# Reordering the last units of an image, softplus passes in PSUM and the place of silu in a pipelined convolution and scan kernel

**Profile.** One profiled execution on the slowest core, in us unless ns is written; L12 is line 12 of the kernel. 1 busy time (PEld: TensorE's weight loads), 2 busy tenths in 40 slices (PEclk: granted clock), 3 DMA queues, 4 the chain that ended last, 5 costly groups with the idle time before them and its releaser, 6 DMA issues. The chain is left out here.

```text
span 4033.0 us, 54359 instructions
## 1 busy us (share of the span) xinstructions
PE 3185.3 (79%) x13644; PEld 1617.1 (40%) x13644; DVE 3157.4 (78%) x3847; ACT 2699.4 (67%) x6662; POOL 3106.8 (77%) x1588
## 2 busy tenths in 40 slices
PE   6978787987878798787978878798887879878522
PEld 3544344443434444344444434444443444443210
DVE  1068788787878878787887878788787878878787
ACT  4467776766777676777767776676777767676532
POOL 0059688796978969697896969789696887969787
PEclk8998898998889898898989889899888989988765
DMA  1035455553545545454553545455354545535454
GB/s 43 1 111 201 149 183 169 173 201 134 194 156 188 188 157 197 138 194 158 192 198 139 202 137 198 158 189 206 133 203 141 189 163 190 205 119 203 152 185 165
DMA packets 187326, 665.46 MB, mean 165 GB/s; under 512 B 22736, under 2 KB 24672, under 8 KB 186976
## 3 DMA queue, kind: packets, MB, share of 16 engines
q1 hardware_dynamic: 186976, 661.47, 47.4%
HBM read 639.76 MB, written 21.63 MB: 164 GB/s over the span
## 5 line engine op out<-in xcount | busy, mean ns | idle before, releaser
L832 PE MATMUL pconv<-pad,diag 128*128 128x464 f16 (+11 forms) x9408 | 2118.8, 380 | 154.6 <-ACT sg L1049 69.5
L832 PEld LDWEIGHTS pconv<-pad,diag 128*128 128x128 f16 x9408 | 932.8, 100 | 1291.4 <-issue 386.5
L1431 POOL TENSOR_TENSOR y<-y,h 128x1024 f32<-128x1024 f32 (+1 forms) x544 | 1231.3, 2263 | 184.3 <-DVE h L598 180.1
L1249 ACT ACTIVATE slot_b<-delta,nega 128x512 f32<-128x512 f32 (+1 forms) x1280 | 808.7, 640 | 837.3 <-DVE slot_c L589 602.1
L1396 POOL TENSOR_TENSOR bx<-bb,u 128x1024 f32<-128x1024 f32 x512 | 1223.6, 2391 | 0.9 <-DMA bb<-bc_rows 0.8
L589 DVE TENSOR_TENSOR_SCAN slot_c<-slot_b,bx 128x512 f32<-128x512 f32 (+1 forms) x768 | 784.8, 1044 | 219.5 <-POOL bx L1396 118.9
L598 DVE TENSOR_TENSOR h<-slot_c,cb 128x512 f32<-128x512 f32 x1152 | 773.6, 673 | 0.0
L589 DVE TENSOR_TENSOR_SCAN slot_c<-slot_b,slot_c,bx 128x512 f32<-128x512 f32 x512 | 663.7, 1296 | 78.4 <-ACT slot_b L1249 17.5
L1135 ACT ACTIVATE diag<-id,chi 128x128 f16<-128x128 f16 x1568 | 499.4, 387 | 2.3 <-PE pconv L832 1.8
L1135 ACT ACTIVATE diag<-id,clo 128x128 f16<-128x128 f16 x1568 | 497.8, 387 | 0.0
L1366 POOL TENSOR_TENSOR delta<-delta,rs 128x512 f32<-128x512 f32 (+1 forms) x96 | 97.9, 1019 | 313.1 <-DVE rs L536 313.1
(11 more groups left out here) (177 smaller groups left out, 3437.2 us busy)
## 6 DMA issues: line engine op xcount, KB each, us to landing
bb<-bc_rows SPq DMA_DIRECT2D x592, 512.0 KB, 4.5
cb<-bc_rows SPq DMA_DIRECT2D x592, 512.0 KB, 4.3
xr<-in_x SPq DMA_DIRECT2D x16, 1024.0 KB, 7.0
out<-ob SPq DMA_DIRECT2D x16, 1024.0 KB
bc_rows<-rows SPq DMA_DIRECT2D x64, 64.0 KB, 3.4
w<-in_w SPq DMA_DIRECT2D x2, 256.0 KB
wc<-in_wc SPq DMA_DIRECT2D x2, 256.0 KB
bc_rows<-rows SPq DMA_DIRECT2D x16, 32.0 KB, 4.0
```

Of the source, the lines that this page charges most:

```text
L832: ins = nc.tensor.matmul(img(bank(pconv, k), W)[:, r0:r1, c0:c1], w, pad[:, t, part, 16 * k + r0 + dy:16 * k + r1 + dy, c0 + dx:c1 + dx], ...
L1249: ins = nc.scalar.activation(slot_b[:, o:o + w], delta[:, so + c:so + c + w], ACT.Exp, scale=nega[:, st, n0 + n:n0 + n + 1])
L1431: pool.tensor_tensor(yv, yv, src[:, 0] if len(src.shape) == 3 else src, ALU.add).then_inc(q_y.sem, 1)
```

**Timings so far.**

| | value |
|---|---|
| median time | 4012.74 us |
| profiled execution, time / span | 4034.78 / 4033.0 us |
| PE busy | 3185.3 us (79%) |
| VectorE (DVE) busy | 3157.4 us (78%) |
| GpSimd (POOL) busy | 3106.8 us (77%) |
| ScalarE (ACT) busy | 2699.4 us (67%) |
| TensorE's granted clock, mean | 0.882 of full |

**Task.**

```python
def layer0(v):                       # v: group-normalised image, 32 groups
    key = softmax(K_w @ v + K_b)     # 49 x 1024, over the pixels
    f = conv0(v @ key.T)             # 256 x 49
    f = conv1(relu(layernorm(f) * ln_w + ln_b))
    return depthwise_conv7x7(v, f)   # one filter for each image and channel

def ssm(x, xw, dtw, dtb, Al, Dv):    # x: 128 channels x L, 16 states
    dts, Bs, Cs = split(xw @ x)
    delta = softplus(dtw @ dts + dtb)
    h = scan(h * exp(delta * -exp(Al)) + delta * Bs * x)   # along L
    return layernorm(sum_n(h * Cs) + x * Dv)

def layer1(v):
    x, z = split(in_w @ v + in_b)
    f1 = c1(x); f2 = conv2s2(f1); f3 = conv2s2(f2)         # 1024, 256, 64 pixels
    y3 = ssm(f3) + flip(ssm(flip(f3)))
    y2 = ssm(f2) + flip(ssm(flip(f2))) + up2(y3)
    y1 = ssm(f1) + flip(ssm(flip(f1))) + up2(y2)
    return out_w @ (y1 * silu(z)) + out_b

x = x + layer0(groupnorm(x))
out = x + layer1(groupnorm(x))
```

**Change tried.**

1. In the last four units the root of image j's second norm and the norm itself come ahead of diagonal rows of image m; the projection to f goes from unit 36 to unit 35; the copies of f and both lower projections, with the first softplus chunk's two matmuls, go from the bridge into unit 36. Image m's fp16 copy `pad` and its low half are made one channel tile at a time, the second low half in the bridge. Fewer taps are in the bridge (7 in place of 8), and the fourth diagonal row is made in units 1 and 2.
2. For chunks 2 to 5, the full-length ones, softplus' q lies in the PSUM bank that held its argument, in place of `qs` in SBUF. `chunk` is split in `chunk_bc` and `chunk_dt`, `chunk_exp` gives up its copy of the rows to `chunk_rows`, and each step has its own place between the scans' halves.
3. The end of silu(z) goes from units 5 to 7 to units 2 to 4. The norms of the third and second level go from units 7 to 13 to units 4 to 10, and most steps of image m's filter one unit later.

```diff
-        es, qs, rs = (sb(n, [P, 2, HALF]) for n in ("es", "qs", "rs"))
+        es, rs = (sb(n, [P, 2, HALF]) for n in ("es", "rs"))
+        qs = sb("qs", [P, 2, L2])
+        def chunk_bank(c):
+            return bank(pm, 0 if c == 4 else 1)[:, 0:CHUNKS[c][1]]
+        def chunk_q(c):
+            return qs[:, c, 0:CHUNKS[c][1]] if c < 2 else chunk_bank(c)
...
-                nc.vector.scalar_tensor_tensor(er[:, k, 0:n], qs[:, k, 0:n], 1.0, es[:, k, 0:n], ALU.subtract,
+                nc.vector.scalar_tensor_tensor(er[:, k, 0:n], chunk_q(c), 1.0, es[:, k, 0:n], ALU.subtract,
...
-                nc.vector.tensor_tensor(er[:, k, 0:n], qs[:, k, 0:n], er[:, k, 0:n], ALU.subtract).then_inc(ch_sub.sem, 1)
+                rest = er[:, k, 0:n] if c < 2 else chunk_q(c)
+                nc.vector.tensor_tensor(rest, chunk_q(c), er[:, k, 0:n], ALU.subtract).then_inc(ch_sub.sem, 1)
...
-                nc.vector.tensor_tensor(er[:, k, 0:n], er[:, k, 0:n], es[:, k, 0:n], ALU.min).then_inc(ch_min.sem, 1)
+                nc.vector.tensor_tensor(er[:, k, 0:n], rest, es[:, k, 0:n], ALU.min).then_inc(ch_min.sem, 1)
...
             def bridge(i, j, m):
+                if m is not None:
+                    low_half(m, 1)
...
                 if k == PREP + 1:
                     if m is not None:
-                        low_half(m)
+                        low_half(m, 0)
```

TensorE, the bridge and the last units:

```diff
-                some(2, 3)
-                if j is not None:
-                    lower(j, 0)
-                some(3, 4)
-                if j is not None:
-                    lower(j, 1)
-                some(4, 5)
-                if j is not None:
-                    chunk(j, 0)
                 if i is not None:
                     norm_centre(i, 4)
                     norm_centre(i, 5)
...
+                if j is not None and k == PREP + 2:
+                    if i is not None:
+                        pe.wait_ge(n_o.sem, n_o.at(i, STEPS[4]))
+                    if m is not None:
+                        pe.wait_ge(a_w16.sem, a_w16.at(m, 1))
+                    project_f(j, 0)
+                    project_f(j, 1)
                 if k == PREP + 3:
+                    if m is not None:
+                        taps(m, BRIDGE_TAPS[0], BRIDGE_TAPS[1])
                     if j is not None:
...
+                        lower(j, 0)
                     if m is not None:
                         taps(m, BRIDGE_TAPS[1], BRIDGE_TAPS[2])
+                    if j is not None:
+                        lower(j, 1)
+                        chunk_bc(j, 0)
+                        chunk_dt(j, 0)
```

ScalarE, the last units (`tail` stands between the two parts of `row_parts` of a unit):

```diff
+            def tail(j, m, k):
+                if m is not None and k == PREP:
+                    prep(m, 0)
+                    make_row(m, 0, 0, KK)
+                if k == PREP + 1:
+                    if j is not None:
+                        b_normal(j)
+                    if m is not None:
+                        make_row(m, 0, KK)
+                if k == PREP + 2:
+                    if m is not None:
+                        prep(m, 1)
+                    if j is not None:
+                        copy_f(j, 0)
+                    if m is not None:
+                        make_row(m, 1, 0, 5)
+                if k == PREP + 3:
+                    if j is not None:
+                        copy_f(j, 1)
+                    if m is not None:
+                        make_row(m, 1, 5, 9)
+                    if j is not None:
+                        copy_f(j, 2)
+                    if m is not None:
+                        make_row(m, 1, 9)
...
-                if j is not None and k == PREP + 2:
-                    b1(j)
...
+                if j is not None and k == PREP + 1:
+                    b_root(j)
-                row_parts(j, m, k, 0)
+                row_parts(j, k, 0)
...
-                    if k == 5:
+                    if k == 2:
                         silu_exp(i)
-                    if k == 6:
+                    if k == 3:
                         silu_end(i)
```

The tables of units:

```diff
-BRIDGE_TAPS = (0, 1, 3, 3, 3, 3, 6, 8)
+BRIDGE_TAPS = (0, 1, 2, 5, 7)
...
-CHUNK_PE = {0: 3, 13: 4, 14: 5}
-ROWS_OUT = {0: 2, 1: 3, 14: 4, 15: 5}
-CHUNK_MID = {1: 2, 2: 3}
-CHUNK_FIRST = {14: 4, 15: 5}
-CHUNK_LAST = {1: 2, 2: 3, 15: 4, 16: 5}
+ROWS_OUT = {0: 2, 1: 3, 11: 4, 13: 5}
+CHUNK_EXP = {1: 3, 12: 4, 14: 5}
+CHUNK_FIRST = {(1, -4): 2, (2, -1): 3, (13, -1): 4, (15, -1): 5}
+CHUNK_LOG = {2: 3, 13: 4, 15: 5}
+CHUNK_LAST = {(1, -1): 2, (3, -4): 3, (14, -2): 4, (16, -2): 5}
+CHUNK_LOW = {1: 2, 3: 3, 14: 4, 16: 5}
...
+THIRD = {1: ((0, 3), (3, 7)), 2: ((7, 10), (10, 14))}
```

More of the change, by code:

```diff
@@ L463, in a_s0, with low_half @@
                 stats(m, sa, xr, a_stats)
[L465 to L470, removed]
+            def low_half(j, t):
+                dve.wait_ge(a_hi.sem, a_hi.at(j, t + 1))
+                inner = pad[:, t, :, 3:3 + H, 3:3 + W]
+                nc.vector.tensor_tensor(inner[:, 1], img(xh[:, t, :], W), inner[:, 0], ALU.subtract).then_inc(a_pad.sem, 1)
             def a_max_(j):
@@ L609, in products @@
                 for q, p in halves_of(k):
-                    if k in CHUNK_MID and (q, p) == halves_of(k)[2]:
-                        chunk_first(i, CHUNK_MID[k])
+                    at = k, halves_of(k).index((q, p)) - len(halves_of(k))
+                    if at in CHUNK_FIRST:
+                        chunk_first(i, CHUNK_FIRST[at])
+                    if at in CHUNK_LAST:
+                        chunk_last(i, CHUNK_LAST[at])
                     same = late is not None and q not in POOLED and banks(late[0])[late[1]] == banks(q)[p]
@@ L860, in lower, with chunk_bc @@
                 ins.then_inc(b_proj.sem, 1)
-            def chunk(i, c):
+            def chunk_bc(i, c):
                 s, n, fc, st = CHUNKS[c]
+                if c == 0:
+                    pe.wait_ge(b_f.sem, b_f.at(i, 3))
+                else:
+                    pe.wait_ge(ch_rows.sem, ch_rows.at(i, c))
                 if c == 2:
@@ L868, in chunk, with chunk_dt @@
                     pe.wait_ge(n_o.sem, n_o.at(i, STEPS[2]))
[L869 to L875, removed]
+                nc.tensor.matmul(bank(pm, 1 if c == 5 else 0)[0:2 * NS, 0:n], wbc[:, st, :], f[:, fc:fc + n], start=True, stop=True).then_inc(ch_bc.sem, 1)
+            def chunk_dt(i, c):
+                s, n, fc, st = CHUNKS[c]
+                if c == 1:
+                    pe.wait_ge(ch_pos.sem, ch_pos.at(i, 1))
+                if c == 3:
+                    pe.wait_ge(ch_min.sem, ch_min.at(i, 3))
+                if c in (4, 5):
+                    pe.wait_ge(ch_rows.sem, ch_rows.at(i, c + 1))
+                nc.tensor.matmul(chunk_bank(c), wdelta[:, st, :], f[:, fc:fc + n], start=True, stop=True).then_inc(ch_dt.sem, 1)
             def norm_centre(i, k):
@@ L940, in bridge @@
                 if j is not None:
-                    chunk(j, 1)
+                    chunk_bc(j, 1)
+                    chunk_dt(j, 1)
                 if i is not None:
@@ L944, in bridge @@
                     norm_spread(i, 5)
-                some(5, 6)
+                some(2, 3)
                 if j is not None:
@@ L950, in bridge @@
                     output(i, 1)
-                some(6, 7)
+                some(3, 4)
                 if j is not None:
[L953 to L958, removed]
+                    chunk_bc(j, 2)
+                    chunk_dt(j, 2)
+            pre = {10: lambda m: sums1(m, sa, bank(pm, 1), a_sums, a_stats),
+                   11: lambda m: sums2(m, sa, bank(pm, 1), a_sums, a_spread),
+                   16: a_key_, 17: lambda m: (a_turn(m, 0), a_turn(m, 1)), 18: lambda m: (a_turn(m, 2), a_turn(m, 3)),
+                   20: a_kt_, 21: a_fi_, 22: a_f2_, 23: a_sum3, 24: a_sum4, 26: a_wg_}
             def unit(i, j, m, k):
@@ L964, in unit @@
                     taps(j, lo, mid)
-                if m is not None and k == PREP + 2:
-                    taps(m, 0, BRIDGE_TAPS[1])
                 if i is not None:
[L968 to L971, removed]
+                    if k == 0:
+                        chunk_bc(i, 3)
+                    if k == 11:
+                        chunk_bc(i, 4)
                     if 2 <= k < 6:
@@ L976, in unit @@
                     taps(j, mid, some)
+                if i is not None and k == 1:
+                    chunk_dt(i, 3)
+                    flat_init(i)
                 if i is not None and 1 <= k < 5:
@@ L983, in unit @@
                         sums2(j, sg, pconv, b_sums, b_spread)
+                if j is not None and k == PREP + 2:
[5 more added lines that the diff above has]
+                    project_f(j, 1)
                 if k == PREP + 3:
+                    if m is not None:
+                        taps(m, BRIDGE_TAPS[0], BRIDGE_TAPS[1])
                     if j is not None:
[L986 to L991, removed]
+                        lower(j, 0)
                     if m is not None:
```

(107 more changed lines are left out.)

26 lines of the change are left out of this document (10 added, 16 removed).

**After the run.** New time over old: 0.9712, so faster.

The changed kernel took 3898.68 us (median of 4 executions, 3897.22 to 3909.78) against 4013.33 us for the kernel before in the same comparison: a ratio of 0.9712, 95% interval 0.9693 to 0.9732. It is faster by 115 us. The prediction was 3915 us.

The account below looks back on a forecast made before the run. No engine was taken to bound the whole pass; GpSimd nearly saturates full-length units, with VectorE close behind. Terms 5 + 2 + 1.5 = 8.5 us, kept as 6.5, over 15 passes give 4012.7 - 98 = 3915 us, range 3855 to 3985.

Parts of the forecast that it names:

- The bridge: Around the bridge, VectorE idles 8.38 us until the first chunk's q; 5 us of it expected back each pass.
- The norm comes 2 us earlier: Before the first q: the norm's root no longer waits for a unit of rows, bringing the norm forward about 2 us.
- The short form of softplus' passes: Softplus' first pass, operands in PSUM: 1.6 us saved for each of four slow passes an image, 6.5 us of VectorE.
- the addition of the terms: Whole pass: 5 + 2 + 1.5 = 8.5 us saved, of which 6.5 us kept.
- 2 us for softplus: Softplus' passes: only what GpSimd waits for counts; it waited 2.02 us there, so 2 us a pass.
- Silu: Silu's product, 2.40 us of GpSimd in a saturated stretch, meets holes in the second level: 1.5 us a pass counted.
- The discount of 2 us for new waits: Whole pass: later diagonal rows and taps, and the second low half in the bridge, cut 8.5 to 6.5 us.
- The way to the other side: First units: TensorE lacks weights, convolution ends late, each pass 2 us longer, about 4043 us; chance of slower 0.09.

Follow-up runs that it names:

- places alone: The changed kernel with q back in SBUF and the old order of the last units and bridge: 4113.12 us, ratio 1.0207 to the kernel before.

**Why the prediction came out in range, and where it was wrong.**

The kernel became faster by 115 us, to 3898.7 us where 3915 us was forecast. The main cause is the new order of the last four units and the bridge, called the new tail here. With the new tail alone on the kernel before, and 8 taps kept in the bridge, the time was 3923.1 us, a ratio of 0.9733 against 0.9712 for the whole change. The total was near; its split over the parts was not. Here q is the sum 1 + e whose logarithm softplus takes, and a chunk is one piece of the sequence that softplus works on.

- **The bridge: the mechanism was right, the term too small.** The prediction said that norm, projection and copies of f stand behind diagonal weights in ScalarE's queue, and counted 5 us a pass. With the old tail put back and all else of the change kept, the kernel took 4019.9 us, so the tail is worth 109 us, or 7.3 us a pass; by the traces 7.0 us of a pass are in the last units and the bridge. VectorE's wait for the first q fell from 8.38 to 4.25 us, and the whole stretch from unit 33 to the next silu clip from 52.1 to 45.6 us. The order alone is the smaller part: with the rows put ahead of norm and copies again the kernel took 3931.6 us (20 us of the gain gone, in an interval that just touches that of the change). What the prediction passed over is that 21 of 49 diagonals of an image, 0.29 us each, leave the stretch ahead of q for the bridge behind it and for units 1 and 2. With these back, behind the copies, it took 3972.1 us (61 us gone). What the earlier places of TensorE's projections bring by themselves was not measured.
- **"The norm comes 2 us earlier": right in direction.** Counted from the moment when VectorE had added the whole convolution, xg (the normalised image) was done 15.5 us later before and 11.1 us later after, in the mean of 14 images. That is 4.4 us, more than twice the term. From xg's end to the first q only 1.1 us were gained (14.0 to 12.9 us), not 3.
- **The short form of softplus' passes: right for VectorE.** It was to save 6.5 us of VectorE a pass. The full-length passes fell from 252 to 132 us in all, 7.5 us for each of 16 images. With q put back in SBUF and all else of the change kept, the passes took 277 us and the kernel 4010.4 us, so in the changed schedule this part is worth 96 us.
- **The step that failed is the addition of the terms.** The prediction added 2 us for softplus and 1.5 us for silu to the tail and treated the places of their steps as free. They weren't: with q in SBUF and the old tail, so with only the new places of softplus, silu, the lower norms and the filter, the kernel took 4113.1 us, 83 us more than before. So the parts are: new places +83 us, q in PSUM -96 us, new tail -109 us, with the sum of -122 us against -116 us by the ratio. Measured together, PSUM and places bring little: over the old tail 4019.9 us, a ratio of 0.9984 (0.9965 to 1.0004), which is 6 us and within noise, and over the new tail 0.9712 against 0.9733, which is 8 us with intervals that overlap (the two kernels also differ by one tap in the bridge). That is about 0.5 us a pass, where 3.5 us were counted. No run has q in PSUM with softplus' steps at their old places, and none moves the norms or the filter alone, so which of the new places cost the 83 us stays open.
- **Silu: size about right.** With silu back in the units where GpSimd is saturated the kernel took 3932.0 us; that is 20 us of the gain or 1.3 us a pass, for which 1.5 us stood in the sum.
- **The discount of 2 us for new waits** was real, and it was in the second level. The stretch from the clip to unit 5 grew from 43.1 to 45.4 us, with a new wait of 4.00 us of VectorE for the fourth chunk's logarithm. That chunk's q lives in the bank of the third chunk, so TensorE's matmul for it waits until the third is through, and its logarithm then stands in ScalarE's queue behind two copies, two decays and six diagonals. Over the whole execution VectorE waited 93.7 us for logarithms, where it was 11.8 us before. The new tail isn't the main reason: with it alone and 8 taps the stretch took 43.3 us. With the whole change but q in SBUF it took 48.0 us, so the new places cost here and q in PSUM gives part of it back.
- **The way to the other side** was named as diagonals put off, so that the convolution ends late. Nothing of that appeared: unit 33, in which VectorE adds up the convolution, took 9.9 us in both traces. But a relative of it nearly cost everything. With the new tail alone, with its 7 taps in the bridge instead of 8, the time was 4023.5 us, a ratio of 0.999: the first tap of the second channel tile and VectorE's emptying of the accumulator, for which it waits, each slid into the next unit, and the last softplus chunk's matmuls stand behind that tap. TensorE waited 6.13 us, ScalarE 8.02 us and VectorE 4.45 us. In the changed kernel TensorE waits there too, 6.79 us, but it has issued both of that chunk's matmul pairs by then: they stand two units and one unit earlier.

That the total came within 16 us is in part luck. The tail gave 7.3 us a pass where 5 us were counted, and the rest gave about 0.5 us where 3.5 us less the discount of 2 us were counted. The two errors have opposite signs.

What stays open: why the units 18 to 32 take 73.1 to 73.8 us in three of the runs (q in SBUF, old tail, places alone) and 71.3 us in the changed kernel. VectorE waits there for the filter's matmul, and the granted clock in units 18 to 23 was 0.92 after, 0.89 with q in SBUF and 0.87 with the old tail. The clock alone doesn't explain it: the kernel before and the two with the new tail alone took 71.0 to 71.3 us there at 0.87 to 0.89, with the filter's steps one unit earlier. No run varied the clock or the filter's places alone.

**What to carry to other kernels.**

In a pipeline with fixed instruction orders, find the engine whose queue stands ahead of the next stage's first instruction, and move out of that stretch what can be done in another engine's shadow; here moving work away gave three times what reordering gave. Undoing each part alone isn't enough to split a gain: here two undoings each gave nearly all of it back. Only the runs with a part alone, and with two undone at once, showed that the tail carried the gain and that q in PSUM paid for the new places. Whoever changes a count that shifts a schedule (here one tap) should look where an instruction with a late dependence now stands, and what queues behind it.

**What the runs showed of the hardware.**

The same VectorE pass over 128 x 512 float32 took 0.67 to 0.69 us in all 64 cases with one operand in PSUM, and up to 3.77 us with both operands in SBUF while GpSimd was running its own products. The PSUM passes met GpSimd too: in 50 of the 64 GpSimd was busy for over nine tenths of the pass, and none took over 0.69 us. In the run with q put back in SBUF the pass took 0.68 us as well where GpSimd was idle, so it is the overlap that costs and not the place alone. Before the change a pass of 2.77 us and one of 1.14 us stood 6 us apart. The Trainium skill, GPSIMD Engine Reference, section Specifications, says that GpSimd's SBUF interfaces are shared with VectorE and that it contends with instructions with two SBUF inputs; the trace agrees, with 252 us of such passes against 132 us.

The granted clock of TensorE was low where its queue waited. It was 0.82 in units 12 to 17 of the changed kernel, where TensorE was busy for 66% of the time, and 1.00 (2.4 GHz) in units 24 to 32, where it was never idle. In units 33 to 35, busy for 27%, it was 0.62, so for more than half of that stretch TensorE ran at 1.2 GHz. The matmuls that the next image waits for are in just that stretch: the eight of the projection to f took 5.62 us there, as this row of TensorE's timeline after shows:
```profile
1822.51 5.62 PE L851 MATMUL pm<-xg,wf 128*128 128x512 f32 x8 [3.42 <-ACT xg L1209]
```
Before the change the projection came right behind the six matmuls of one tap and took 3.84 us:
```profile
1651.10 3.84 PE L841 MATMUL pm<-xg,wf 128*128 128x512 f32 x8
```
One matmul of the projection took 1.06 us at 1.2 GHz and 0.59 us at 2.4 GHz. Its durations over all 16 images (minimum, median and maximum in ns) moved from the second to the first, before and then after:
```profile
L841 PE MATMUL pm<-xg,wf x128: 592/592/1192, 223.6 to 3785.0; 128*128 128x512 f32 x128
```
```profile
L851 PE MATMUL pm<-xg,wf x128: 592/1061/1195, 217.6 to 3660.1; 128*128 128x512 f32 x128
```
In the mean of 16 images the projection took 5.9 us after and 4.4 us before, so the earlier projection gives 1.5 us of its lead back to the low clock.
